# A local-attention macaron layer on one core: new order of all engines in the loop, rope tables made once

### Which function is being tuned?

```python
x = x + 0.5 * ffn_stack(layernorm(x))     # 6 layers
x = x + attention(layernorm(x))           # 4 heads over 2048 keys, window mask
x = x + 0.5 * ffn_stack(layernorm(x))     # the same 6 layers

# ffn_stack, each layer (16 heads of 64, windows of 32, inner 1024, hidden 341):
x = attn_layer(shift_tokens(x), Wqkv, qs, ks, Wo) + x
x = ffn_layer(shift_tokens(x), g, b, W1, b1, W2, b2) + x

# attn_layer, for q and for k (scale is inverted for k):
q = q / norm(q) * qs
q = q * cos * scale + rotate_half(q) * sin * scale
sim = 8 * q @ k.T over the own window of 32 and the one before; masked; softmax; @ v; @ Wo
# ffn_layer: layer norm, x @ W1 + b1, split in a and gate, a * gelu(gate) @ W2 + b2
```

### What does the change do?

- **Tables once.** Rope times gain is made for all six layers before the first step (`make_tables`: 24 pieces of 128 x 1024, four for each layer). The four pieces of layer 0 go into the resident `table`, and the others through three buffers into DRAM scratch (`table_scr`; SP stores them after the fold stores). In the loop SP loads each quarter of `table` anew once per layer, when the units that read the old quarter are past (`load_tables`).
- **Swap in the raw copy.** ACT copies A to `raw` with the two halves of each head already exchanged, in two instructions (`keep_raw`); POOL's `swap_halves` is then one instruction on straight data instead of two.
- **Halo and FFN norm on ScalarE.** The halo moves from POOL to ACT (one copy with the decay as scale, ahead of the copies of the means, a step later than before). The scaling to `xn` moves from DVE to the head of ACT's odd steps.
- **Mask in pieces.** Two mask matmuls of 128 x 128 by 512 become eight of 32 x 32 by 512. Piece (e, w) takes rows of group (w + e) mod 4 and writes partitions of group w in bank e of S.
- **New order and lags.** Every engine's `body` is written anew. DVE does `roots` of unit s-1 at the head of step s instead of that of unit s at the end of step s, then the maximum and subtraction of unit s-2, then the q part of unit s, the softmax of s-2, the k part of s. PE takes the third hidden chunk into the next step and the halves of `mixed` to other places; the centring comes after the k projection. Semaphore counts are rewritten to match; 96 + 7 = 103 steps as before.

```diff
--- before.py
+++ after.py
...
+TABLES = 4
+STEPS = UNITS + 7
...
+        def table_wait(eng, st, u):
+            layer, g = u // TILES, u % TILES * TABLES // TILES
+            if st.block == 0 and layer == 0:
+                eng.wait_ge(table_ready, g + 1)
+            else:
+                eng.wait_ge(table_in[g], 16 * (st.block * DEPTH + layer))
...
+            for g in range(TABLES):
...
+                sp.wait_ge(table_ready, g + 1)
+                sp.dma_start(table_scr[0].rearrange("p (t k) -> p t k", t=TILES)[:, c, :], table[:, c, :])\
+                  .then_inc(first_kept, 16)
+            for n in range(TABLES, TABLES * DEPTH):
+                layer, g = n // TABLES, n % TABLES
+                w = TILES // TABLES * 4 * DH
+                sp.wait_ge(table_ready, n + 1)
+                sp.dma_start(table_scr[layer][:, g * w:(g + 1) * w], table_out[n % 3]).then_inc(table_kept[n % 3], 16)
+            sp.wait_ge(first_kept, 16 * TABLES)
...
+            def load_tables(blk, layer, g):
+
+                seen = blk * UNITS + (layer - 1) * TILES + (g + 1) * TILES // TABLES
+                sp.wait_ge(t1_k, seen)
+                sp.wait_ge(sw_k, seen)
+                c = slice(g * TILES // TABLES, (g + 1) * TILES // TABLES)
+                sp.dma_start(table[:, c, :], table_scr[layer].rearrange("p (t k) -> p t k", t=TILES)[:, c, :])\
+                  .then_inc(table_in[g], 16)
...
+                for layer in range(1 - blk, DEPTH):
+                    for g in range(2):
+                        load_tables(blk, layer, g)
...
+                    for g in range(2, TABLES):
+                        load_tables(blk, layer, g)
...
-            def make_table(st, lag):
-                wait(pool, t1_k, st.count(lag, 2))
...
-                pool.tensor_tensor(table[st.par(lag)], rope[:, st.tile(lag), :], qk_gain[:, st.layer(lag), :],
-                                   ALU.mult).then_inc(table_ready, 1)
+            def make_tables():
+
+                n = TILES // TABLES
+                for k in range(TABLES * DEPTH):
+                    layer, g = k // TABLES, k % TABLES
+                    dst = table[:, g * n:(g + 1) * n, :]
+                    if layer:
+                        dst = table_out[k % 3].rearrange("p (t k) -> p t k", t=n)
+                        wait(pool, table_kept[k % 3], 16 * ((k - TABLES) // 3))
+                    pool.tensor_tensor(dst, rope[:, g * n:(g + 1) * n, :],
+                                       qk_gain[:, layer:layer + 1, :].to_broadcast([P, n, 4 * DH]), ALU.mult)\
+                        .then_inc(table_ready, 1)
...
-                    for h in range(2):
-                        last = pool.tensor_tensor(dst[:, :, h, :], src[:, :, 1 - h, :],
-                                                  tab[:, h:h + 1, :].to_broadcast([P, HEADS, DH // 2]), ALU.mult)
-                    last.then_inc(sw_s, 1)
...
+                    pool.tensor_tensor(swapped.rearrange("p (c d) -> p c d", d=DH),
+                                       raw[n].rearrange("p (c d) -> p c d", d=DH),
+                                       tab.unsqueeze(1).to_broadcast([P, HEADS, DH]), ALU.mult).then_inc(sw_s, 1)
...
+                def normalise(u, n, add_s, rot_s):
...
+                    pool.wait_ge(root_done, st.roots(u))
+                    pool.tensor_tensor(r, r, rn[u % 2][:, n * HEADS:(n + 1) * HEADS].unsqueeze(2)
...
-                if st.on(LP):
-                    swap_halves(0, raw_q, sw_q, add_k, st.count(LP, 1))
...
-                    add_swapped(1, sw_k, t1_k, add_k)
-                if st.on(LS):
-                    here, there = k_t[st.par(LS)], k_t[1 - st.par(LS)]
-                    pool.wait_ge(kt_sb, 2 * st.count(LS))
-                    wait(pool, scores_ps, st.count(LS, 1))
-                    pool.tensor_scalar(there[:, :, 0:WIN], here[:, :, P:P + WIN], decay[:], None, ALU.mult)                        .then_inc(halo, 1)
-                if st.on(LP):
-                    normalise(0, add_q, rot_q)
-                    normalise(1, add_k, rot_k)
-                if st.on(LP - 1):
-                    make_table(st, LP - 1)
+                u = st.unit(0)
...
+                    wait(pool, add_k, st.tiles(u - 1))
+                    swap_halves(u, 0, raw_q, sw_q)
+                    add_swapped(u, 0, sw_q, t1_q, add_q)
+                    pool.wait_ge(add_q, st.tiles(u))
+                    swap_halves(u, 1, raw_k, sw_k)
+                    add_swapped(u, 1, sw_k, t1_k, add_k)
+                    normalise(u, 0, add_q, rot_q)
+                    normalise(u, 1, add_k, rot_k)
...
+                if s % 2:
+                    wait(dve, y1_ps, st.duos((s - 5) // 2))
+                else:
+                    wait(dve, mix_ps, st.duos((s - 4) // 2))
...
+                    table_wait(dve, st, u)
...
+                u, even = st.unit(0), st.s % 2 == 0
+                if even and st.duo_on(8):
+                    hidden(st.duo(8), 1)
+                if st.on(1) or st.duo_on(7):
+                    roots(st)
...
+                    dve.tensor_reduce(smax, s3, AX, ALU.max).then_inc(max_done, 1)
...
+                if even and st.duo_on(6):
...
+                    dve.tensor_tensor(hi, H[1][HALF:P, 0:W2T], hi, ALU.add).then_inc(res1, 1)
...
+                    dve.tensor_tensor(s3, s3, smax.unsqueeze(2).to_broadcast([P, HEADS, SLOTS]), ALU.subtract)\
+                       .then_inc(sub_done, 1)
+                if even and st.duo_on(8):
+                    hidden(st.duo(8), 2)
+                if st.on(0):
+                    first_part(u, 0, raw_q, qt_ps, t1_q)
+                    sums(u, 0, sq_q, red_q)
...
                     dve.tensor_tensor(prob.rearrange("p (h k) -> p h k", k=SLOTS), s3,
                                       rsum.unsqueeze(2).to_broadcast([P, HEADS, SLOTS]), ALU.mult)\
                        .then_inc(prob_done, 1)
-                    dve.wait_ge(prob_done, st.count(LG))
-                    wait(dve, mean_ps, st.count(LG, 1))
+                if st.on(0):
+                    first_part(u, 1, raw_k, kt_ps, t1_k)
+                if not even and st.duo_on(7):
...
                     dve.transpose(prob_t, prob).then_inc(pt_sb, 1)
...
+                if st.on(0):
+                    sums(u, 1, sq_k, red_k)
+                if even and st.duo_on(8):
...
+                    dve.wait_ge(y2_ps, st.duos(d))
...
+                    dst = raw[n].rearrange("p (c h d) -> p c h d", h=2, d=DH // 2)
+                    src = A[:].rearrange("p (c h d) -> p c h d", h=2, d=DH // 2)
+                    for h in range(2):
+                        last = act.activation(dst[:, :, h, :], src[:, :, 1 - h, :], ACT.Copy)
+                    last.then_inc(raw_s, 1)
...
+                if not even and st.duo_on(7):
+                    d = st.duo(7)
+                    act.wait_ge(root_done, st.roots(2 * d + 6))
...
+                        last = act.activation(xn[:, j * P:(j + 1) * P], H[0][:, j * P:(j + 1) * P], ACT.Copy,
+                                              scale=rn[0][:, 2 * HEADS + j:2 * HEADS + j + 1])
+                    last.then_inc(xn_done, 1)
+                if st.on(0):
+                    keep_raw(u, 0, proj_q, sw_q, sq_q, raw_q)
+                if even and st.duo_on(8):
+                    hidden(st.duo(8), 2)
+                if st.on(0):
...
                     act.activation(S[:], S[:], ACT.Exp).then_inc(exp_done, 1)
...
+                if st.on(1):
+                    queries(u - 1, 0)
+                    queries(u - 1, 1)
+                if st.on(0):
+                    keep_raw(u, 1, proj_k, sw_k, sq_k, raw_k)
+                if even and st.duo_on(6):
+                    d = st.duo(6)
...
                     last.then_inc(var_done, 1)
...
+                if not even and st.duo_on(7):
+                    hidden(st.duo(7), 0)
+                if st.on(1):
...
+                        act.activation(k_t[v % 2][:, 4 * n:4 * n + 4, WIN:WIN + P],
...
+                if st.on(0):
+                    squared(u, 1, raw_k, red_k, sq_k)
+                if not even and st.duo_on(7):
+                    hidden(st.duo(7), 1)
...
+                    here, there = k_t[v % 2], k_t[1 - v % 2]
...
+                    act.activation(there[:, :, 0:WIN], here[:, :, P:P + WIN], ACT.Copy, scale=decay[:, 0:1])\
+                       .then_inc(halo, 1)
...
                     act.activation(here[:, 0:2], A[:].rearrange("p (w h t) -> p w h t", w=2, t=WIN),
...
                     act.activation(here[:, 2:4], TT[:].rearrange("p (w h t) -> p w h t", w=2, t=WIN),
...
+                if st.on(0):
...
+                    wait(pe, t1_k, st.tiles(u - 1))
+                    wait(pe, mean_a, st.tiles(u - 3))
+                    project(u, 0, proj_q)
+                if even and st.duo_on(8):
+                    hidden(st.duo(8), 2)
+                if not even and st.duo_on(7):
```

(57 more changed lines are left out.)

439 lines of the change are left out of this document (174 added, 265 removed).

### Where does the old version spend its time?

One profiled execution on the slowest core, in us unless ns is written; L12 is line 12 of the kernel. 1 busy time (PEld: TensorE's weight loads), 2 busy tenths in 40 slices (PEclk: granted clock), 3 DMA queues, 4 the chain that ended last, 5 costly groups with the idle time before them and its releaser, 6 DMA issues. The chain is left out here.

```text
span 3744.6 us, 100399 instructions
## 1 busy us (share of the span) xinstructions
PE 3338.3 (89%) x40864; PEld 2196.9 (59%) x40864; DVE 3035.0 (81%) x5568; ACT 2371.6 (63%) x3592; POOL 2911.1 (78%) x1933
## 2 busy tenths in 40 slices
PE   3699999999999999997898699999999999999997
PEld 2456666666666666665455366666666666666664
DVE  2588888888888888885567688888888888888885
ACT  1366667666676666763367466666776766667663
POOL 0699989999999899993000799989999999889992
PEclk9799999999999999998689799999999999999998
DMA  5200000000000000000100000000000000000000
GB/s 177 74 2 2 2 30 2 2 30 2 30 2 2 30 2 2 2 2 1 72 1 2 1 2 2 2 30 2 11 21 2 30 2 2 30 2 2 2 2 12
DMA packets 31790, 58.65 MB, mean 16 GB/s; under 512 B 11494, under 2 KB 23910, under 8 KB 27494
## 3 DMA queue, kind: packets, MB, share of 16 engines
q1 hardware_dynamic: 31334, 52.23, 4.1%
HBM read 42.79 MB, written 9.44 MB: 14 GB/s over the span
## 5 line engine op out<-in xcount | busy, mean ns | idle before, releaser
L399 POOL TENSOR_TENSOR arena<-arena 128x512 f32<-128x512 f32 x768 | 960.6, 1272 | 150.1 <-ACT arena L741 95.4
L408 POOL TENSOR_TENSOR arena<-arena 128x1024 f32<-128x1024 f32 x384 | 908.1, 2365 | 30.1
L415 POOL TENSOR_TENSOR arena<-arena 128x1024 f32<-128x1024 f32 x384 | 723.0, 1904 | 203.7 <-DVE arena L515 203.3
L945 PE MATMUL ps_a<-w_qk,stream 128*128 128x512 f32 x1536 | 755.8, 615 | 32.7 <-DVE arena L525 29.1
L962 PE MATMUL ps_h<-arena,w_vo 128*128 128x256 f32 x3072 | 729.6, 380 | 0.0
L525 DVE TENSOR_TENSOR arena<-ps_a,arena 128x1024 f32<-128x1024 f32 x384 | 465.3, 1212 | 302.0 <-POOL arena L386 172.2
L962 PEld LDWEIGHTS ps_h<-arena,w_vo 128*128 128x128 f32 x3072 | 562.7, 191 | 65.8
L938 PEld LDWEIGHTS ps_t<-ident,arena 128*128 128x128 f32 x3072 | 355.9, 143 | 357.2 <-POOL arena L415 244.4
L938 PE MATMUL ps_t<-ident,arena 128*128 128x128 f32 x3072 | 410.6, 277 | 116.8 <-POOL arena L415 116.7
L800 ACT ACTIVATE arena<-ps_a 128x1024 f32<-128x1024 f32 x192 | 196.7, 1024 | 419.1 <-PE ps_t L956 419.1
L531 DVE TENSOR_REDUCE arena<-arena 128x16 f32<-128x1024 f32 x384 | 455.5, 1208 | 2.8
(11 more groups left out here) (150 smaller groups left out, 5790.9 us busy)
## 6 DMA issues: line engine op xcount, KB each, us to landing
w_qk<-fWqkv SPq DMA_DIRECT2D x12, 1024.0 KB, 4.9
w_vo<-vo_scr SPq DMA_DIRECT2D x10, 1024.0 KB, 7.4
vo_scr<-arena SPq DMA_DIRECT2D x4, 1024.0 KB, 4.0
w<-w_scr SPq DMA_DIRECT2D x10, 341.0 KB, 8.6
arena<-fWqkv SPq DMA_DIRECT2D x6, 512.0 KB, 8.1
arena<-fWo SPq DMA_DIRECT2D x6, 512.0 KB, 8.7
w<-fW SPq DMA_DIRECT2D x12, 192.0 KB, 5.7
rope<-c_rope SPq DMA_DIRECT2D x1, 2048.0 KB
```

Of the source, the lines that this page charges most:

```text
L399: last = pool.tensor_tensor(dst[:, :, h, :], src[:, :, 1 - h, :], tab[:, h:h + 1, :].to_broadcast([P, HEADS, DH // 2]), ALU.mult)
L408: pool.tensor_tensor(r, r, swapped, ALU.add).then_inc(add_s, 1)
L415: pool.tensor_tensor(r, r, rn[st.par(LP)][:, n * HEADS:(n + 1) * HEADS].unsqueeze(2) .to_broadcast([P, HEADS, DH]), ALU.mult).then_inc(rot ...
L945: last = pe.matmul(A[:, n * 512:(n + 1) * 512], stream[:, c0:c0 + P], w_qk[:, st.layer(LP) % 2, off:off + 512], start=True, stop=True)
```

### How long did it take before?

| | before |
|---|---|
| median of 3 runs | 3748.65 us (3746.11 to 3748.66) |
| profiled execution, first to last instruction | 3744.6 us |
| TensorE matmul (PE) busy | 3338.3 us, 89% |
| VectorE (DVE) busy | 3035.0 us, 81% |
| GpSimd (POOL) busy | 2911.1 us, 78% |
| ScalarE (ACT) busy | 2371.6 us, 63% |
| DMA over the span | 58.65 MB, mean 16 GB/s |

### What was predicted before the run?

The prediction took a ring through DVE's roots and POOL's normalising and table as the bound. From a span of 3744.6 us, minus 220 for steps, plus 53 at the start, came 3578, and 3582 as median; range 3505 to 3716.

### What happened to the run time?

Faster: a run takes 4.1% less time than it did.

The changed kernel takes 3589.73 us (median of 4 runs, 3583.9 to 3598.41) against 3747.38 us in runs beside it: a ratio of 0.9589, 95% interval 0.9569 to 0.9608, so 158 us faster. The profiled execution spans 3596.6 us, 7 us above the median; it was the slowest of the four.

What follows compares the result with a forecast made beforehand.

Steps and rivals of the forecast that it cites:

- The size of the step: Steady loop: a step falls from 16.67 us to 15.45, with PE or DVE as the new bound.
- The floors: Work each engine needs per step after the change: PE 15.1 to 15.7 us, DVE 15.0, POOL 13.8.
- The gain of the steps: Some 180 steps at full pace, each 1.22 us shorter, gain 220 us.
- the ring: DVE's roots, POOL's normalising and table, DVE's next q product: 4.5 us of a step are POOL's; the change opens it.
- The start: Before the first swap: seven tables free in POOL's idle time, 17 more delay it; cost 53 us, 45 to 75.
- Loads in the loop: SP's table quarters land far ahead of use: cost nothing, or 4 to 8 us for each quarter that comes late.
- The sum: Whole kernel: 3744.6 - 220 + 53 = 3578 us of span, with the median 4 above at 3582.
- The smaller terms: Per-piece costs: mask 0.5 us a unit on PE; on ACT halo 0.42, scaling 0.29, split raw copy some 0.06 more.
- A new wait: Rival: ACT's exp or the transposed probabilities end after PE arrives, 0.5 to 0.8 us a step; 3700 to 3716 us; 20 in 100.
- Mask pieces in turn: Rival: PE's mask pieces run one after another, 1.9 us instead of 0.61, giving 3825 us; 10 in 100.
- The ring was not the bound: Rival: PE's work and usual handovers already set the pace, some 16.4 us a step; about 3753 us; 5 in 100.
- POOL's wait for the roots: Sign: POOL's wait for DVE's last root, 81.6 us over 72 steps before, would shrink.

Runs made afterwards that it cites:

- e4: The changed kernel with the mask as before, two whole matmuls instead of eight pieces: 3594.56 us, ratio 0.9607.
- e6: e2 with one more sum over half of the k squares on DVE in each unit, result thrown away: 3521.93 us, ratio 0.9392.
- e8: e2 without the mask matmuls on PE, so the scores are not masked: 3459.3 us, ratio 0.9235.
- e3: The kernel before with one part of the change alone, the tables made once, in the old order: 3765.59 us, ratio 1.0059.
- e2: The changed kernel with tables made per unit again, ahead of POOL's normalising, without the DRAM round trip: 3506.89 us, ratio 0.9368.
- e9: e2 with the swap in two POOL products, xn scaling on DVE and whole mask restored; new order and halo on ACT remain: 3526.39 us, ratio 0.9413.
- e5: e2 with all but the new order and lags undone, the halo on POOL behind its k sum: 3660.46 us, ratio 0.9757.
- e10: e2 with only the halo moved back to POOL, behind its k sum, at the changed kernel's lag: 3636.64 us, ratio 0.9713.
- e1: The changed kernel with POOL's 24 tables held back until DVE has written the sixteen normalised tiles: 3571.69 us, ratio 0.954.
- e7: e2 with one more 128 x 256 copy on ACT per unit, behind exp and ahead of the q copies: 3542.59 us, ratio 0.944.
- e12: The kernel before with only the halo moved to ACT, in the old order: 3744.64 us, ratio 0.9998.
- e11: e10 with POOL's halo made for the unit before, the old lag, a step ahead of the scores: 3504.02 us, ratio 0.936.

### Why was the prediction right, and where it was not?

**The size of the step was right.** The floors (PE 15.1 to 15.7, DVE 15.0, POOL 13.8) gave 15.45; measured are 15.50 and 15.52. That PE is the last of them is borne out by e4, e6 and e8. The close agreement is part luck: the usual step is 15.31, near PE's lower side, and the mean comes up to 15.51 by stops that the prediction did not have. POOL needs 1014.62/77 = 13.2 us, its swap 2.37 as said.

**The gain of the steps.** 204 us instead of 220. The prediction took 16.67 us from the one stretch of before; the mean over its stacks was 16.59.

**The cause of the ring was half wrong.** "Tables stand ready, so DVE's q product no longer follows POOL's normalising" gave the first place to the tables. e3 shows that this alone ends DVE's wait for the table and leaves PE's wait for the same normalising, with a usual step as before; e2 shows that it isn't needed. The other half, the new order, with the roots at the head of the next step so that POOL's normalising lies beside DVE's maximum and PE's projection, is what opens the ring (e9), together with a halo that is there in time. Not seen at all: with the new lags the halo must be early or on another engine (e5, e10).

**The start was mis-sized:** 53 us forecast, 69 measured. The step that failed is that the seven tables "lie in that idle time and are free". POOL was idle, but DVE was not: the norm's scalings waited out POOL's products, the folds came later, and the first swap with them. e1 takes 14.5 us of it away and meets the forecast of 172 within 2.

**Loads in the loop, "Nothing",** was wrong by some 21 us against e2: no wait for a table shows in the steady steps, but in six steps PE stopped behind a load, most likely for its own instructions, with which the prediction did not reckon.

**The sum.** 3582 us against 3589.73 is nearer than its terms. The gain was 16 us too high and the start 16 too low; 13 us that were not forecast came back in the filling and between the stacks, and in span the forecast is 19 us off (3578 against 3596.6). The median is only 8 us off because it lies 7 us below the span, where the forecast put it 4 above.

**The smaller terms.** The mask: 31.0/76 = 0.41 us a unit against 0.61 before, forecast 0.5. The halo on ACT took 0.52 (0.42), a scaling 0.36 (0.29), the split raw copy 1.20 (1.1), and ACT stayed off the bound.

**The rivals.** *A new wait*: its place is real, PE's wait for the q copies, but 0.24 us in every second step and not 0.5 to 0.8 a step; e7 shows that in e2 there is next to no room left behind it. *Mask pieces in turn*: refuted. Eight pieces span 0.41 us, the first score starts 0.34 us after the first piece, and four row groups wrote one bank in that time; e4, with the whole mask, is 0.20 us a step slower. So here, with pieces on different partitions, the rule of the Trainium skill (page "TensorEngine Tiling (Array Packing)", section "Restrictions and Gotchas") that the prediction weighed cost nothing. *The ring was not the bound*: refuted by e9, whose step is 15.53 with nearly the same work on PE as before, while the halo's move by itself brought nothing (e12). What POOL's wait for the roots would do, shrink, was a wrong sign to look for.

### What carries over to other kernels?

A wait that a change removes may stand in a ring with two closings; look for who else waits for the same producer, and ask of each engine's list when a result is due, not how full the engine is: a halo of 0.92 us cost 130 us where it came late (e10) and nothing where it came a step earlier (e11). A change in the total can hide a price that the usual step shows (e4). Work put in one engine's idle time isn't free if another engine needs what it holds meanwhile; and precomputing 0.73 us a unit, which lay in idle time once the order was right, cost 83 us. Of all that the change did, order and timely halo carry nearly everything; with tables made per unit the kernel runs in 3507 us (e2).

### What did the runs show of the hardware?

- A DVE scaling from SBUF to SBUF beside POOL products of 128 x 1024 lasts up to 2.38 us instead of 0.33; 16 of them, beside seven products, took 18.45 us instead of 4.58 (changed kernel, kernel before).
- PE stops among 128 small matmuls with no one to wait for: 0.4 to 1.1 us at 20 places of e2, and 2.7 to 3.0 us where a table load of 0.5 MB ran at the time (changed kernel); behind five of those six stops the granted clock fell to 0.50 to 0.64. In all fourteen traces a 16 KB block of instructions ends 1.2 to 1.7 us before each of the 189 such stops of over 0.4 us is over. The Trainium skill, page "Runtime: NRT & Kernel Launch", section "Instruction fetch mechanics", says that the cost of crossing from one such block to the next is mostly hidden. Here, where it shows, it shows at these small matmuls.
- Eight bf16 mask matmuls of 32 x 32 by 512, from four row groups into the same two banks, ran side by side in 0.41 us; two of 128 x 128 by 512 took 0.60, and the step is 0.20 us longer with them (e4).
